# A graph layer on one core: counting degrees with steps on ScalarE, and gathers without a bound

### Which function is being tuned?

```python
# x (100000, 256) f32; src, dst (25000,) int32, dst sorted; W1, W2 (256, 256); b (256,)
out_deg = maximum(segment_sum(ones, src), 1)          # how often a node is a source
t1  = x @ W1
msg = (t1[src] + x[src] * x[dst] @ W2) / (sqrt(out_deg[src]) * sqrt(out_deg[dst]))[:, None]
agg = segment_sum(msg, dst)
e   = where(in_cnt[:, None] > 0, t1 + agg, 0) + b
e   = leaky_relu(e, 0.01);  e = e / maximum(norm(e), 1e-12)
return layernorm(x + e)
```

### Which lines change?

The high-digit mask of a tile becomes a row of steps with one more column (392): four of five are made by ScalarE as the sign of the column number less the digit plus a half (-1 or 1), the fifth by VectorE as 0 or 2. The count of a digit is then half the difference of two neighbouring sums. Ten batches of counting per dense step become eight. Gathers and look-ups carry no bound: their indices are cut at the last row beforehand, padded look-ups point at an entry that is never a source, and the scatter, which keeps its bound, gets indices of its own. Two fills are gone from GpSimd's stream (`xd`, and a row of `xs` ahead of the first gather), and one on VectorE.

```diff
-    PER_STEP = 10
+    PER_STEP = 8
+    HC = HI + 1
+    HI_DVE = 1
...
-            nc.gpsimd.iota(iota_i[:, :], pattern=[[1, HI]], base=0, channel_multiplier=0).then_inc(s_iota, 1)
-            nc.gpsimd.memset(xd[:, :, :], 0.0).then_inc(s_xd_zero, 1)
+            nc.gpsimd.iota(iota_i[:, 0:LO], pattern=[[1, LO]], base=0, channel_multiplier=0)
+            nc.gpsimd.iota(iota_i[:, LO:LO + HC], pattern=[[1, HC]], base=-1, channel_multiplier=0).then_inc(s_iota, 1)
...
                     nc.gpsimd.indirect_dma_start(
-                        xs[:, t % KX, :], None, x, bass.IndirectOffsetOnAxis(ap=rix[:, t, 0:1], axis=0),
-                        bounds_check=last_row, oob_is_err=False).then_inc(s_xsin[t % 8], 16)
+                        xs[:, t % KX, :], None, x, bass.IndirectOffsetOnAxis(ap=rix[:, t, 0:1], axis=0)).then_inc(s_xsin[t % 8], 16)
...
                     nc.gpsimd.indirect_dma_start(
-                        xd[:, t % KD, :], None, x, bass.IndirectOffsetOnAxis(ap=rix[:, t, 1:2], axis=0),
-                        bounds_check=last_row, oob_is_err=False).then_inc(s_xdin[t % 8], 16)
+                        xd[:, t % KD, :], None, x, bass.IndirectOffsetOnAxis(ap=rix[:, t, 1:2], axis=0)).then_inc(s_xdin[t % 8], 16)
...
                             look[:, t, k:k + 1], None, table,
-                            bass.IndirectOffsetOnAxis(ap=tix[:, t, k:k + 1], axis=0),
-                            bounds_check=last_entry, oob_is_err=False).then_inc(s_look[g % NL], 16)
+                            bass.IndirectOffsetOnAxis(ap=tix[:, t, k:k + 1], axis=0)).then_inc(s_look[g % NL], 16)
...
-                        out, bass.IndirectOffsetOnAxis(ap=rix[:, t, 1:2], axis=0), xd[:, t % KD, :], None,
+                        out, bass.IndirectOffsetOnAxis(ap=six[:, t, 0:1], axis=0), xd[:, t % KD, :], None,
                         bounds_check=last_row, oob_is_err=False).then_inc(s_scat[p % 4], 16)
...
-            nc.gpsimd.memset(xs[0:1, 0, :], 0.0).then_inc(s_xd_zero, 1)
-            pool.wait_ge(s_xd_zero, 2)
...
+            def highs(k):
+                if k == 0:
+                    act.wait_ge(s_step_at, 1)
+                if k >= HB:
+                    act.wait_ge(s_hist, k - HB + 1)
+                for t in batch(k):
+                    if t % HT >= HI_DVE:
+                        last = nc.scalar.activation(oh_hi[:, k % HB, t % HT, :], iota_h[:, LO:LO + HC], ACT.Sign,
+                                                    bias=step_at[:, t:t + 1])
+                last.then_inc(s_highs, 1)
+
             def dense_step(c):
+                counted = range(PER_STEP * c, min(PER_STEP * (c + 1), BATCHES)) if c >= 0 else range(0)
+                for k in counted[:len(counted) // 2]:
+                    highs(k)
                 if is_chunk(c - 3):
                     dense_norm(c - 3, 0, R // 2)
                 if is_chunk(c - 4):
                     store(c - 4)
+                for k in counted[len(counted) // 2:]:
+                    highs(k)
...
-            nc.vector.tensor_copy(rix[:, :, 0], cols[:, 0, :])
+            nc.vector.tensor_scalar(rix[:, :, 0], cols[:, 0, :], float(N - 1), None, ALU.min)
+            nc.vector.tensor_scalar(rix[:, :, 1], cols[:, 1, :], float(N - 1), None, ALU.min)
...
-            nc.vector.scalar_tensor_tensor(out=rix[:, :, 1], in0=same[:, :], scalar=float(SKIP),
+            nc.vector.scalar_tensor_tensor(out=six[:, :, 0], in0=same[:, :], scalar=float(SKIP),
                                            in1=cols[:, 1, :], op0=ALU.mult, op1=ALU.add).then_inc(s_rix, 1)
...
                 for t in batch(k):
-                    nc.vector.tensor_scalar(oh_lo[:, k % HB, t % HT, :], iota_h[:, 0:LO], hilo[:, 0, 0, t:t + 1], None,
-                                            ALU.is_equal)
-                    last = nc.vector.tensor_scalar(oh_hi[:, k % HB, t % HT, :], iota_h[:, :], hilo[:, 1, 0, t:t + 1], None,
-                                                   ALU.is_equal)
-                last.then_inc(s_onehot, 1)
+                    if t % HT < HI_DVE:
+                        nc.vector.tensor_scalar(oh_hi[:, k % HB, t % HT, :], iota_h[:, LO:LO + HC], hilo[:, 1, 0, t:t + 1],
+                                                2.0, ALU.is_ge, ALU.mult)
+                    last = nc.vector.tensor_scalar(oh_lo[:, k % HB, t % HT, :], iota_h[:, 0:LO], hilo[:, 0, 0, t:t + 1],
+                                                   None, ALU.is_equal)
+                last.then_inc(s_lows, 1)
...
             for k in range(BATCHES):
-                pe.wait_ge(s_onehot, k + 1)
+                pe.wait_ge(s_lows, k + 1)
+                pe.wait_ge(s_highs, k + 1)
```

More of the change, by code:

```diff
@@ L46, in gnn_resnorm @@
     SKIP = 1 << 18
+    ONE = N % LO * HI + N // LO
     LN_EPS = 1e-5
@@ L127, in gnn_resnorm @@
         rix = sb("rix", [P, TILES, 2], I32)
+        six = sb("six", [P, TILES, 1], I32)
         look = sb("look", [P, TILES, 2])
@@ L151, in gnn_resnorm @@
         with ExitStack() as shared:
-            iota_i = sb("iota_i", [P, HI], I32, stack=shared)
+            iota_i = sb("iota_i", [P, LO + HC], I32, stack=shared)
             bb = sb("bb", [P, D], stack=shared)
@@ L166, in gnn_resnorm @@
         with ExitStack() as early:
-            iota_h = sb("iota_h", [P, HI], F16, stack=early)
+            iota_h = sb("iota_h", [P, LO + HC], F16, stack=early)
+            step_at = sb("step_at", [P, TILES], stack=early)
             hilo = sb("hilo", [P, 2, 2, TILES], stack=early)
@@ L170, in gnn_resnorm @@
                 oh_lo = sb("oh_lo", [P, HB, HT, LO], F16, stack=shared)
-                oh_hi = sb("oh_hi", [P, HB, HT, HI], F16, stack=shared)
+                oh_hi = sb("oh_hi", [P, HB, HT, HC], F16, stack=shared)
             with ExitStack() as shared:
                 root = sb("root", [P, 2, HI], stack=shared)
+                below = sb("below", [P, 2, HI], stack=shared)
         kr = sb("kr", [P, NK, 2, P])
@@ L193, in gnn_resnorm @@
         s_zero = sem("s_zero")
-        s_xd_zero = sem("s_xd_zero")
         s_look_one = sem("s_look_one")
@@ L209, in gnn_resnorm @@
         s_rix = sem("s_rix")
-        s_onehot = sem("s_onehot")
+        s_lows = sem("s_lows")
+        s_step_at = sem("s_step_at")
+        s_highs = sem("s_highs")
         s_hist = sem("s_hist")
@@ L347, in _ @@
                                     base=0, pattern=[[-1, P]], channel_multiplier=1).then_inc(s_ident, 1)
-            nc.gpsimd.iota(iota_i[:, :], pattern=[[1, HI]], base=0, channel_multiplier=0).then_inc(s_iota, 1)
-            nc.gpsimd.memset(xd[:, :, :], 0.0).then_inc(s_xd_zero, 1)
-            last_entry = pool.to_reg(TABLE - 1)
+            nc.gpsimd.iota(iota_i[:, 0:LO], pattern=[[1, LO]], base=0, channel_multiplier=0)
+            nc.gpsimd.iota(iota_i[:, LO:LO + HC], pattern=[[1, HC]], base=-1, channel_multiplier=0).then_inc(s_iota, 1)
             last_row = pool.to_reg(N - 1)
@@ L589, in _ @@
                                           ALU.logical_shift_right))
-            setup(nc.vector.tensor_copy(hilo[:, :, :, :], hilo_i[:, :, :, :]))
-            nc.vector.memset(look[0:1, :, :], 1.0).then_inc(s_rix, 1)
+            nc.vector.tensor_copy(hilo[:, :, :, :], hilo_i[:, :, :, :]).then_inc(s_rix, 1)
             dve.wait_ge(s_rix, 2)
+            nc.vector.tensor_scalar(step_at[:, :], hilo[:, 1, 0, :], -1.0, 0.5, ALU.mult, ALU.add).then_inc(s_step_at, 1)
             def table_indices():
@@ L598, in table_indices @@
                 setup(last)
-                setup(nc.vector.memset(tix[0:1, :, :], SKIP))
+                setup(nc.vector.memset(tix[0:1, :, :], ONE))
             def one_hots(k):
@@ L604, in one_hots @@
                 for t in batch(k):
-                    nc.vector.tensor_scalar(oh_lo[:, k % HB, t % HT, :], iota_h[:, 0:LO], hilo[:, 0, 0, t:t + 1], None,
-                                            ALU.is_equal)
-                    last = nc.vector.tensor_scalar(oh_hi[:, k % HB, t % HT, :], iota_h[:, :], hilo[:, 1, 0, t:t + 1], None,
-                                                   ALU.is_equal)
-                last.then_inc(s_onehot, 1)
+                    if t % HT < HI_DVE:
[4 more added lines that the diff above has]
+                last.then_inc(s_lows, 1)
             def clip():
                 dve.wait_ge(s_hist, BATCHES)
-                nc.vector.tensor_scalar(root[:, 0, :], hist[0][:, 0:HI], 1.0, None, ALU.max)
-                nc.vector.tensor_scalar(root[:, 1, :], hist[1][:, 0:HI], 1.0, None, ALU.max).then_inc(s_clip, 1)
+                for m in range(2):
+                    last = nc.vector.tensor_scalar(below[:, m, :], hist[m][:, 0:HI], 0.5, None, ALU.mult)
+                setup(last)
+                for m in range(2):
+                    last = nc.vector.scalar_tensor_tensor(out=root[:, m, :], in0=hist[m][:, 1:HC], scalar=0.5,
+                                                          in1=below[:, m, :], op0=ALU.mult, op1=ALU.subtract)
```

(8 more changed lines are left out.)

### What did one profiled run look like?

One profiled execution on the slowest core, in us unless ns is written; L12 is line 12 of the kernel. 1 busy time (PEld: TensorE's weight loads), 2 busy tenths in 40 slices (PEclk: granted clock), 3 DMA queues, 4 the chain that ended last, 5 costly groups with the idle time before them and its releaser, 6 DMA issues.

```text
span 1345.8 us, 16629 instructions
## 1 busy us (share of the span) xinstructions
PE 766.5 (57%) x3665; PEld 513.9 (38%) x3665; DVE 1086.6 (81%) x3835; ACT 797.8 (59%) x2074; POOL 1017.5 (76%) x1004
## 2 busy tenths in 40 slices
PE   1867001111222222232209999999999999998930
PEld 0433000000111111121106667677767767765630
DVE  8999899999999999999985666666666666665650
ACT  0001677777787777777785555555555556554650
POOL 6787777777777777777776777777777777777775
PEclk9998555555666666666659999999999999999975
DMA  5322999999999999999973333333344333433221
GB/s 214 125 66 76 346 388 371 361 381 369 356 375 369 381 341 351 358 344 351 344 290 93 96 101 106 110 108 109 109 114 115 114 113 115 116 112 110 90 95 64
DMA packets 85708, 287.58 MB, mean 214 GB/s; under 512 B 27598, under 2 KB 42641, under 8 KB 60776
## 3 DMA queue, kind: packets, MB, share of 16 engines
q1 hardware_dynamic: 30056, 116.45, 25.6%
q10 hardware_dynamic: 14368, 102.81, 18.4%
q0 software_dynamic: 41184, 67.26, 17.0%
HBM read 168.44 MB, written 128.85 MB: 221 GB/s over the span
## 4 chain that ended last, share of the span: by engine, by line
DVE 46%; PE 37%; DMA 8%; POOL 4%; issue 2%; ACT 2%; ACTq 0%; POOLq 0%; DVEq 0%
PE ps L831 20%; DVE bst L646 16%; DVE xy L623 14%; PE ps L803 6%; PE ps L792 6%; DMA out_dram<-xd,rix 4%; DVE mv L639 3%; DVE oh_hi L607 3%; DVE oh_lo L605 3%; PE ps L816 2%; POOL out_dram L389 2%; PE ps L825 2%; DMA xy<-in_x_dram 2%; ACT xy L435 2%; DMA out_dram<-xy 2%
## 5 line engine op out<-in xcount | busy, mean ns | idle before, releaser
L435 ACT ACTIVATE xy<-xy,nmr,rstd 128x256 f32<-128x256 f32 (+1 forms) x783 | 404.2, 587 | 159.8 <-DVE nmr L631 159.8
L379 POOL DMA_INDIRECT look<-degree_root_table,tix x396 | 394.5, 996 | 120.6 <-issue 120.0
L792 PE MATMUL ps<-xs,match 128*1 128x256 f32 x394 | 124.3, 398 | 468.0 <-ACT xs L476 372.3
L831 PE MATMUL ps<-w_sb,ab 128*128 128x256 f32 x1584 | 390.3, 402 | 0.0
L831 PEld LDWEIGHTS ps<-w_sb,ab 128*128 128x128 f32 x1584 | 308.5, 200 | 66.8 <-issue 24.8
L646 DVE BATCH_NORM_STATS2 bst<-xy 128x6 f32<-128x256 f32 (+1 forms) x783 | 262.6, 412 | 0.0
L360 POOL DMA_INDIRECT xs<-in_x_dram,rix x198 | 205.4, 1037 | 60.4 <-issue 57.7
L389 POOL DMA_INDIRECT out_dram<-xd,rix x198 | 199.1, 1006 | 65.0 <-issue 56.7
L370 POOL DMA_INDIRECT xd<-in_x_dram,rix x198 | 202.5, 1023 | 60.3 <-issue 60.3
L623 DVE TENSOR_TENSOR xy<-xy,ps 128x2048 f32<-128x2048 f32 x98 | 219.9, 2244 | 5.1 <-DMA xy<-in_x_dram 5.1
L792 PEld LDWEIGHTS ps<-xs,match 128*1 128x1 f32 x394 | 17.7, 81 | 520.5 <-issue 520.0
(11 more groups left out here) (77 smaller groups left out, 914.6 us busy)
## 6 DMA issues: line engine op xcount, KB each, us to landing
xy<-in_x_dram SPq DMA_DIRECT2D x97, 1024.0 KB, 8.6
out_dram<-xy ACTq DMA_DIRECT2D x97, 1024.0 KB, 8.5
kr<-edge_keys SPq DMA_DIRECT2D x99, 128.0 KB, 3.3
look<-degree_root_table,tix POOLq DMA_INDIRECT x396, 6.0
xs<-in_x_dram,rix POOLq DMA_INDIRECT x198, 2.9
xd<-in_x_dram,rix POOLq DMA_INDIRECT x198
out_dram<-xd,rix POOLq DMA_INDIRECT x198, 2.4
xy<-in_x_dram SPq DMA_DIRECT2D x1, 672.0 KB, 9.0
```

The lines of the kernel that those rows point to most:

```text
L379: nc.gpsimd.indirect_dma_start(look[:, t, k:k + 1], None, table, bass.IndirectOffsetOnAxis(ap=tix[:, t, k:k + 1], axis=0), bounds_check=la ...
L435: ins = nc.scalar.activation(xy[0:pc, slot, r, :], xy[0:pc, slot, r, :], ACT.Identity, scale=rstd[0:pc, slot, r:r + 1], bias=nmr[0:pc, slo ...
L792: nc.tensor.matmul(ps_c, match[:, t // 2 % NM, t % 2, 0:1], xs[:, t % KX, :], start=True, stop=True).then_inc(s_csum, 1)
L831: last = nc.tensor.matmul(acc, ab[:, q % NA, m, h, k, :], w_sb[:, m, k, :], start=False, stop=(h == 1 and m == 1 and k == KB - 1))
```

### What were the times without the change?

| | before |
|---|---|
| time, median of 3 (range) | 1345.02 us (1344.88 to 1347.33) |
| the profiled execution's own time, its span | 1347.59 us, 1345.8 us |
| PE busy | 766.5 us (57%) |
| DVE busy | 1086.6 us (81%) |
| ACT busy | 797.8 us (59%) |
| POOL busy | 1017.5 us (76%), 1004 instructions |
| DMA moved | 287.58 MB |

### What was expected?

GpSimd's queue of 990 indirect DMAs was taken to set the end; 4.6 us of gap plus 0.6 us of fill, 5 us off, gave 1340 us at an unchanged price; predicted 1338 us, 8 in 10 between 1266 and 1344.

### What happened to the run time?

The kernel now needs 2.7% less time.

The changed kernel takes 1308.7 us (median of 4, 1307.85 to 1311.15) against 1345.08 us: ratio 0.9729, 95% interval 0.9712 to 0.9746. The profiled execution of before (1347.59 us) ran 2.5 us over its median, so what is told from the two traces adds up to 39.5 us and not to 36.4.

The account below looks back on a forecast made before the run.

Parts of the forecast that it names:

- the path: GpSimd's queue of 990 indirect DMAs, first gather to last scatter, sets the end; TensorE and VectorE have slack.
- an unbounded gather costs GpSimd what a bounded one does: Gathers and look-ups on GpSimd: dropping the bound saves nothing per instruction; held likeliest by a little.
- The forecast at an unchanged price: Whole kernel: 4.6 us from the gap plus 0.6 us from a small fill, 5 us off, so 1340 us.
- the stated range: Time of the changed kernel: between 1266 and 1344 us, 8 times in 10.
- the gap of 4.91 us: GpSimd's only gap, before the first scatter, waiting for the dense part's stores; only this and 0.6 us come off.
- near 705 us: GpSimd before the first scatter: the look-ups would still end near 705 us despite shorter counting.
- some 20 us sooner: Counting and the dense part: end some 20 us sooner, as VectorE's high-digit masks, at most 51 us, go to ScalarE.
- a small fill ahead of the first gather: GpSimd's start: removing a small fill ahead of the first gather takes 0.6 us off the path.
- cheaper by a tenth: GpSimd's 792 unbounded gathers: 0.1 us less each, up to 79 us; dense part and TensorE hold the end near 1280.
- The strongest way to the other side: Counting on ScalarE: sign masks cost twice 325 ns, dense stores end some 12 us past 711, 1354 us; slower 0.09.

### Why the prediction had the path right and the price wrong

The forecast was 1338 us, a gain of 7 us; measured were 1308.7 us, a gain of 36.4 us (ratio 0.9729, 0.9712 to 0.9746). The direction held, the size did not.

**The main cause of the gain.** GpSimd issues 990 indirect DMAs nearly back to back, and from the first gather on the time is the length of that queue plus its one gap, ahead of the first scatter. Without a bound a look-up's descriptors take 944 ns instead of 996, and those of a gather in the tail, behind the first scatter, 946 and 982 instead of 999 and 1028. Some 0.05 us on 792 instructions shorten the queue by some 40 us: the look-ups end sooner, and 13.6 us come off the tail. Quicker counting and the missing fill of the destination buffer ended the dense stores 26 us earlier, so that the first scatter could follow, at 685.77 us instead of 711.66. With the bounds put back alone the kernel took 1338.25 us, 29.6 us more; with counting left as it was, but bounds and fills gone, 1329.05 us, 20.4 us more. Against the kernel before those two runs gain 7.3 and 16.5 us, some 24 together though the fills are gone in both; the whole change gains 36, because the first scatter waits for the later of two ends, that of the look-ups and that of the dense stores.

**The step that failed: "an unbounded gather costs GpSimd what a bounded one does".** This was held likeliest by a little, and it decided the number: the term stood at nothing and measured some 0.05 us per instruction, 29.6 us of the time. The argument was that gathers of destinations, which skip rows, cost about as much as gathers of sources, which leave out only a padding row (1023 and 1037 ns). That says what a skipped row costs, not what the bound costs, and it did not even show the first: with all rows fetched and no bound, destinations are still the cheaper ones, 946 ns to 982. With bounds and all indices in range the old price came back (look-ups 997 ns, gathers in the tail 1030 and 998), so the bound is paid whether it skips or not. It is paid 792 times on the engine whose queue sets the end. The forecast at an unchanged price, 1340 us, is close to what the kernel takes with the bounds put back, 1338.25 us; for the 2 us between that sum and the 1338 us predicted no term is given. That 1308.7 us lies in the stated range is due to the range being stretched over a cheaper gather.

**The path.** That GpSimd's queue sets the end, and that at the old price little more than the gap of 4.91 us ahead of the first scatter could be gained (7.3 us, with the bounds put back): right. The look-ups were to end near 705 us at the old price; with the bounds put back the last one started at 700.96 us, in part because the first gather started 1.9 us sooner, where the forecast had 0.6. With only the look-ups bounded again they ended 20.9 us later, 12.3 us of which fell into the changed kernel's gap of 12.57 us, and the time was 1316.3 us.

**Dense part "some 20 us sooner".** The first scatter, which waits for it, came 25.9 us sooner. Counting gave 19.8 of them (705.57 us with bounds and fills gone and counting as before, 685.77 with the whole change). The other 6 come in the main from the large fill of the destination buffer on GpSimd, which the forecast did not price: it had counted only a small fill ahead of the first gather. VectorE's first cast took 12.95 us beside the large fill and 0.28 us without. With that fill alone put back the kernel took 1315.3 us and the first scatter was 7.05 us later. The row was in the trace of before: 13 us for a cast of 256 numbers should have been asked about. So 20 us was about right for counting, while the whole 26 had a second cause that the forecast did not have.

**Unbounded gathers "cheaper by a tenth", 0.1 us each, for 1280 us.** The price fell by about half of that in the tail and for the look-ups, so this case was too far down. It was to be held by the dense part and by TensorE. The first is right: the look-ups now end before the dense part, which holds the first scatter for 12.57 us. TensorE holds nothing at the price measured: it is done at about 1257 us and GpSimd scatters on to 1295.

**The strongest way to the other side: a row of steps costs ScalarE twice the 325 ns of VectorE's mask, counting is no shorter, and the dense stores end some 12 us past 711, for 1354 us.** (A first scatter 12 us later would have made some 1357 us.) The rows of steps did come close to that price, 607 ns each by the mean, 0.51 us apart. Counting was still shorter, ending at 112.1 us instead of 133.5, since VectorE and ScalarE work side by side and VectorE's first add started 5.1 us sooner. With the fuller gathers (293.19 MB moved, 287.58 before) the dense stores still ended sooner. Near 150 us GpSimd had to wait for earlier gathers to land, 2.8 us over four gathers, which the kernel before did not; that fell ahead of the gap, and whether the fuller rows caused it is not shown.

### What carries over to other kernels?

Find the engine whose queue has no holes and price a change per instruction there: 50 ns on 792 instructions was worth more here (29.6 us when put back) than up to 51 us of work taken from an engine with a higher busy share (20.4 us when put back). Where a stage starts at the later of two ends, work out both, since changes to each alone say little of changes to both. And an instruction that takes forty times as long as others of its size may be waiting for a neighbour: look at what runs beside it.

### What did the runs show of the hardware?

- A bound on an indirect DMA of 128 indices (`bounds_check` with `oob_is_err=False`, always set together here) costs GpSimd 46 to 53 ns, whether a row is 4 bytes (996 ns with, 944 without) or 1 KB (999 and 946), and whether some indices are out of range (996, 1028 and 999 ns in the kernel before) or none is (997, 1030 and 998 ns with the bounds put back).
- A fill on GpSimd of 13.74 us held a cast on VectorE for 12.95 us. The Trainium skill (SBUF — State Buffer, Who interferes with whom) says that VectorE and GpSimd share one pair of ports, taken for a whole instruction, and that a cast can need it; the trace agrees, 12.95 us beside the fill against 0.28 us without it.
- With the bounds gone and counting as before, making a gather's descriptors on GpSimd took 1.40 us beside back-to-back 16-bit masks on VectorE, and 0.95 us beside the fp32 add that followed. The same section of the Trainium skill lists `tensor_scalar`, which makes these masks, among the operations that can contend for that pair under conditions; the trace agrees that gathers slow beside them. How much is lost varies: 1.02 us beside the masks behind that add (48 to 58 us), and in the kernel before 1.05 us in one stretch (39 to 51 us) and 1.40 us in another (85 to 90 us). Why was not tried and stays open.
